# A table lookup and the expert mixture that uses it, run as one stream over column tiles, with every chunk weighted on VectorE

**Profiler page.** The page is one execution under the profiler, slowest core; times in us unless marked ns, Lnnn a source line. Parts: engine busy times, 40 slices in busy tenths (PEclk is TensorE's granted clock), DMA queues, the critical chain, the costliest instruction groups (busy, mean ns, idle before and its releaser), DMA issues. The chain is left out here.

```text
span 1721.6 us, 26407 instructions
## 1 busy us (share of the span) xinstructions
PE 1424.6 (83%) x9904; PEld 842.8 (49%) x9904; DVE 899.5 (52%) x2163; ACT 562.3 (33%) x1212; POOL 306.6 (18%) x362
## 2 busy tenths in 40 slices
PE   1988999998898768999993699743439999999998
PEld 1642677775576657877772255322323333333332
DVE  3333255555465211112212555488838878888886
ACT  0121333432220101111110100133437767676675
POOL 3610000002002663222221100214430000000000
PEclk9975589996799888999995599566659999999999
DMA  9300000000410334344441000078440000000000
GB/s 217 79 1 1 1 2 2 2 2 2 134 31 1 74 97 99 93 105 118 102 108 44 0 1 1 18 124 125 106 126 13 21 24 18 24 17 25 17 9 9
DMA packets 63241, 85.72 MB, mean 50 GB/s; under 512 B 33347, under 2 KB 51795, under 8 KB 61219
## 3 DMA queue, kind: packets, MB, share of 16 engines
q1 hardware_dynamic: 53261, 71.32, 17.6%
q0 software_dynamic: 8592, 8.65, 2.7%
q10 hardware_dynamic: 1260, 4.06, 1.0%
HBM read 65.37 MB, written 18.63 MB: 49 GB/s over the span
## 5 line engine op out<-in xcount | busy, mean ns | idle before, releaser
L1830 DVE TENSOR_TENSOR mx_hw<-mx_gelu,mx_p_w 128x436 f32<-128x436 f32 x640 | 346.9, 602 | 79.7 <-PE mx_p_w L1898 78.1
L1802 ACT ACTIVATE mx_gelu<-mx_p_h 128x436 f32<-128x436 f32 x640 | 292.5, 539 | 132.8 <-PE mx_p_h L1884 132.8
L1898 PE MATMUL mx_p_w<-mx_wts,mx_sel 96*128 96x436 bf16 x640 | 226.1, 353 | 6.3 <-DMA mx_wts<-wt 6.3
L1884 PE MATMUL mx_p_h<-zmov,w1mov 99*128 99x436 bf16 x640 | 225.0, 352 | 7.4 <-DVE mx_sel L1822 7.4
L1898 PEld LDWEIGHTS mx_p_w<-mx_wts,mx_sel 96*128 96x128 bf16 x640 | 62.3, 97 | 193.4 <-DVE mx_hw L1830 132.3
L1860 PE MATMUL mx_p_c<-mx_hw,mx_w 128*32 128x436 f32 x1280 | 149.9, 540 | 0.3 <-DVE mx_hw L1830 0.3
L1206 DVE TENSOR_TENSOR ex_hid<-ex_sg,ex_p_u 128x272 f32<-128x272 f32 x96 | 42.0, 438 | 175.4 <-ACT ex_sg L1195 175.4
L1243 PE MATMUL ex_p_y<-ex_w_d,ex_hid 128*91 128x192 f32 (+1 forms) x576 | 99.6, 333 | 31.8 <-DVE ex_yo L1211 16.5
L1236 PE MATMUL ex_p_g<-ex_xT,ex_w_gu 96*128 96x272 f32 x384 | 107.9, 405 | 8.8 <-issue 7.8
L1243 PEld LDWEIGHTS ex_p_y<-ex_w_d,ex_hid 128*91 128x91 f32 (+1 forms) x576 | 91.6, 161 | 41.2 <-DVE ex_hid L1206 22.2
L1173 POOL DMA_INDIRECT y<-ex_yo,index x48 | 72.3, 1507 | 201.8 <-DVEq L1214 151.4
(11 more groups left out here) (280 smaller groups left out, 2248.7 us busy)
## 6 DMA issues: line engine op xcount, KB each, us to landing
ex_w_gu<-in_we_gu SPq DMA_DIRECT2D x16, 1152.0 KB, 7.7
ex_w_d<-in_we_d SPq DMA_DIRECT2D x16, 576.0 KB, 9.1
mx_wts<-wt SPq DMA_DIRECT2D x40, 163.5 KB, 3.2
wt<-lk_wT SPq DMA_DIRECT2D x17, 384.0 KB, 5.3
zmov<-z_parts SPq DMA_DIRECT2D x6, 544.0 KB
w1mov<-w_parts SPq DMA_DIRECT2D x6, 512.0 KB
x<-in_pix ACTq DMA_DIRECT2D x2, 1080.0 KB, 30.6
x<-in_pix SPq DMA_DIRECT2D x2, 1080.0 KB, 35.1
```

The costliest lines, as they stand in the source:

```text
L1802: act.activation(g[m % CG][:], p_h[at % 3][:], ACT.Gelu_apprx_tanh).then_inc(s_g, 1)
L1830: dve.tensor_tensor(hw[m % 8][:], g[m % CG][:], p_w[at % 3][:], ALU.mult).then_inc(s_hw, 1)
L1884: pe.matmul(p_h[at % 3][:], w1mov[:, s, c * 128:(c + 1) * 128], zmov[:, s, cols(t)], start=True, stop=True).then_inc(s_ph, 1)
L1898: pe.matmul(p_w[at % 3][:], sel[:, c % 8, :], wts[:, 2 * s + c // 8, :], start=True, stop=True).then_inc(s_pw, 1)
```

**Old kernel.**

- median of 3 runs: 1724.44 us (1721.32 to 1728.14)
- profiled execution, its own time: 1723.45 us
- its span: 1721.6 us
- TensorE busy in the span: 1424.6 us (83%)
- VectorE busy in the span: 899.5 us (52%)
- ScalarE busy in the span: 562.3 us (33%)
- from 1200 to 1250 us (lookup): TensorE, VectorE busy, granted clock: 20.22, 41.69 of 50 us, 0.70
- from 1250 to 1300 us (end of lookup, start of mixture): 23.16, 18.66 of 50 us, 0.62
- from 1600 to 1650 us (mixture): 50.00, 40.50 of 50 us, 1.00
- mixture's multiply on VectorE, all 640: 346.9 us busy, 602 ns each
- lookup's `max` on VectorE, all 136: 18.2 us busy

**Computes.**

```python
z = jnp.einsum('nd,sdr->nsr', xf, P)
scores = jnp.einsum('nsr,smr->nsm', z, C)
topv, topi = jax.lax.top_k(scores, K)
w = jax.nn.softmax(topv, axis=-1)
sidx = jnp.arange(S)[None, :, None]
W1g, b1g, W2g, b2g = W1[sidx, topi], b1[sidx, topi], W2[sidx, topi], b2[sidx, topi]
h = jax.nn.gelu(jnp.einsum('nsr,nskrh->nskh', z, W1g) + b1g)
yl = jnp.einsum('nskh,nskhr->nskr', h, W2g) + b2g
comb = jnp.einsum('nskr,nsk->nsr', yl, w).reshape(xf.shape[0], S * R)
out = jax.nn.gelu(comb @ G1 + g1b) @ G2 + g2b
```

**Modification.** The two stages become one. Before the stream, three of the 17 token tiles are looked up; the other 14 are placed between the chunks of the mixture tiles ahead of the one that needs them, at fixed chunk numbers (`SCORES`, `MAX`, `MARK0`, ...). The column tiles are 384 wide once and 448 wide four times, the chunks still 640 and the quads 160. Hidden chunks are made in pairs in two double-bank PSUM buffers, with one gelu for a pair. `p_w` has two buffers in place of three, and `p_c` and `p_l` one bank each. The normalisation and the split of the weights are done on GpSimd, and both transposed halves are copied by ScalarE. The split of W1 and b1, with its way through DRAM, moves to the spiking stage. `SPREAD` is 0, so all four chunks of a quad are weighted on VectorE and the code under `if SPREAD` makes no instruction.

```diff
-XW, XSTEP, NX = 436, 435, 5
+XTS = [0, 384, 832, 1280, 1728, 2176]
+XW = 448
+SPREAD = 0
...
-def spikes_stage(nc, sb, ps, sem, dram, const, hT, xn):
+def spikes_stage(nc, sb, ps, sem, dram, const, hT, xn, w1mov, b2p, sel):
...
+            sp.wait_ge(s_p2, 2)
+            for j in range(3):
+                sp.dma_start(dram["w1_parts"][j], w1p[j][:]).then_inc(s_part, 16)
+                sp.dma_start(dram["b1_parts"][j], b1p[j][:]).then_inc(s_part, 16)
+            sp.wait_ge(s_part, 96)
+            for r, j in enumerate(W_PART):
+                sp.dma_start(w1mov[16 * r:16 * r + 16],
+                             dram["w1_parts"][j].rearrange("(s q) u -> q s u", q=R)).then_inc(s_move, 16)
+            sp.dma_start(w1mov[96:KZ].rearrange("p s u -> p (s u)"),
+                         dram["b1_parts"].rearrange("j a u -> j (a u)")).then_inc(s_move, 16)
+            sp.wait_ge(s_move, 112)
...
+            pool.wait_ge(s_p0, 3)
+            pool.tensor_tensor(w1[:], w1[:], w1p[0][:], ALU.subtract).then_inc(s_rest, 1)
+            pool.tensor_tensor(b1[:], b1[:], b1p[0][:], ALU.subtract).then_inc(s_rest, 1)
+            pool.tensor_tensor(b2[:], b2[:], b2p[0][:], ALU.subtract).then_inc(s_rest, 1)
+            pool.wait_ge(s_p1, 3)
+            pool.tensor_tensor(w1p[2][:], w1[:], w1p[1][:], ALU.subtract).then_inc(s_p2, 1)
+            pool.tensor_tensor(b1p[2][:], b1[:], b1p[1][:], ALU.subtract).then_inc(s_p2, 1)
+            pool.tensor_tensor(b2p[2][:], b2[:], b2p[1][:], ALU.subtract).then_inc(s_p2, 1)
...
-def lookup_stage(nc, sb, ps, sem, dram, const, xn, zmov, w1mov):
-
...
+def stream_stage(nc, sb, ps, sem, dram, const, hT, xn, space, w1mov, b2p, sel, out):
...
+    AHEAD = [-(-XTS[t + 1] // 128) for t in range(NX)]
+    FIRST = AHEAD
+    COUNT = [AHEAD[t + 1] - AHEAD[t] for t in range(NX - 1)] + [0]
+    N0 = AHEAD[0]
+    SCORES, SCORES_COPY, MAX, MARK0, MARK1, DIFF, GAP = 21, 25, 24, 26, 28, 30, 10
+    EXP, MASK, MASK_GAP = 66, 66, 2
+    NORM, R1, R2, TA, CA, TB, CB, STORE = 70, 72, 74, 77, 81, 80, 84, 84
+    MIX, OUT0, OUT1, TAIL_GAP = 8, 12, 16, 2
     with ExitStack() as st:
...
+        g = [space[:, 2 * j * XW:2 * (j + 1) * XW].rearrange("p (y w) -> p y w", y=2) for j in range(3)]
+        hw = [space[:, (6 + j) * XW:(7 + j) * XW] for j in range(8)]
...
+        p_h = [ps(st, f"st_p_h{j}", [128, 2, 512]) for j in range(2)]
+        p_w = [ps(st, f"st_p_w{j}", [128, 512]) for j in range(2)]
+        p_c = ps(st, "st_p_c", [128, 512])
+        p_l = ps(st, "st_p_l", [128, 512])
+        p_z = [p_h[j // 2][:, j % 2, 0:SL] for j in range(4)]
...
+        def by_dve(quad, x):
+
+            return PER * quad + x + 1 - (4 - PER)
+
+        def bank(i):
+
+            return (p_l, p_w[0], p_w[1])[i] if i < N0 else p_l
...
+        def due(t, m, offset, gap=GAP):
+
+            k, r = divmod(m - offset, gap)
+            return FIRST[t] + k if r == 0 and 0 <= k < COUNT[t] else None
...
+            for i in range(N0):
+                store(i)
+            all_kept(N0)
+            sp.wait_ge(s_zst, 192)
+            sp.wait_ge(s_zr, 4)
+            sp.wait_ge(s_pz, NSL)
+            weights(0, 0)
+            weights(0, 1)
+            for t in range(NX):
+                for q in range(NQ):
...
+            def exponentials(i):
+
+                act.wait_ge(s_dif, i + 1)
+                act.activation(ex[i % 4][:], ex[i % 4][:], ACT.Exp)
+                act.activation(e4[i % 4][:], e4[i % 4][:], ACT.Exp).then_inc(s_ex, 1)
...
+            def gelu(t, r):
+
+                at = NP * t + r
+                act.wait_ge(s_ph, at + 1)
+                if at >= 3:
+                    quad, odd = divmod(at - 3, 2)
+                    act.wait_ge(s_hwd, by_dve(quad, 3 if odd else 1))
+                    if SPREAD and not odd:
+                        act.wait_ge(s_hwp, quad + 1)
+                act.activation(g[at % 3][:, :, 0:width(t)], p_h[at % 2][:, :, 0:width(t)],
+                               ACT.Gelu_apprx_tanh).then_inc(s_g, 1)
+
...
+                        if m == EXP:
+                            for k in range(COUNT[t]):
+                                exponentials(FIRST[t] + k)
...
+            def maxima(i):
+
+                dve.wait_ge(s_sc, i + 1)
+                dve.memset(gate[:, 2 * (i % 4):2 * (i % 4) + 1], 0.0)
+                for s in range(SS):
+                    ins = dve.max(best[i % 4][:, s, :], ex[i % 4][:, s, :])
+                ins.then_inc(s_max, 1)
+
+            def mark(i, half):
+
+                if half == 0:
+                    dve.wait_ge(s_max, i + 1)
+                    dve.memset(best[i % 4][:, :, 4:8], -BIG).then_inc(s_blank, 1)
+                    dve.wait_ge(s_blank, i + 1)
+                    dve.memset(gate[:, 2 * (i % 4) + 1:2 * (i % 4) + 2], 0.0)
+                for s in range(4 * half, 4 * half + 4):
+                    ins = dve.match_replace(marks[i % 4][:, s, :], best[i % 4][:, s, :],
+                                            ex[i % 4][:, s, :], -BIG)
+                if half:
+                    ins.then_inc(s_mark, 1)
+
+            def mask(i):
+
+                dve.wait_ge(s_ex, i + 1)
+                dve.tensor_reduce(den[i % 4][:], e4[i % 4][:], AX, ALU.add).then_inc(s_sum, 1)
+                dve.wait_ge(s_mark, i + 1)
+                dve.wait_ge(s_sum, i + 1)
+                dve.reciprocal(den[i % 4][:], den[i % 4][:])
+                dve.scalar_tensor_tensor(ex[i % 4][:], marks[i % 4][:], -BIG, ex[i % 4][:], ALU.is_equal,
+                                         ALU.mult).then_inc(s_msk, 1)
+
...
+            def times(t, m):
+
+                quad, x = NQ * t + m // 4, m % 4
+                at = NC * t + m
+                dve.wait_ge(s_g, at // 2 + 1)
+                dve.wait_ge(s_pw, by_dve(quad, x))
+                if quad >= 2:
+                    dve.wait_ge(s_quad, quad - 1)
+                dve.tensor_tensor(hw[at % 8][:, 0:width(t)], g[at // 2 % 3][:, m % 2, 0:width(t)],
+                                  p_w[(by_dve(quad, x) - 1) % 2][:, 0:width(t)], ALU.mult).then_inc(s_hwd, 1)
+
...
+                    if m % 4 >= 4 - PER:
+                        times(t, m)
+                    if t and m == OUT0 + TAIL_GAP:
                         result(t - 1, 0)
-                    if t and m == OUT1 + 3:
+                    if t and m == OUT1 + TAIL_GAP:
                         result(t - 1, 1)
+                    i = due(t, m, MAX)
+                    if i is not None:
+                        maxima(i)
+                    i = due(t, m, MARK0)
+                    if i is not None:
+                        mark(i, 0)
+                    i = due(t, m, MARK1)
+                    if i is not None:
+                        mark(i, 1)
+                    i = due(t, m, MASK, MASK_GAP)
+                    if i is not None:
...
+            def hidden(i):
+
+                t, r = divmod(i, NP)
+                if i >= 2:
+                    pe.wait_ge(s_g, i - 1)
+                if r == 0:
+                    pe.wait_ge(s_zm[t % 2], 96 * (t // 2 + 1))
+                for y in range(2):
+                    s, c = place(2 * r + y)
+                    mm = pe.matmul(p_h[i % 2][:, y, 0:width(t)], w1mov[:, s, c * 128:(c + 1) * 128],
+                                   zmov[t % 2][:, s, 0:width(t)], start=True, stop=True)
+                mm.then_inc(s_ph, 1)
+
+            def weight(t, m):
+
+                quad, x = NQ * t + m // 4, m % 4
+                s, c = place(m)
+                k = by_dve(quad, x) - 1
                 if c == 0:
-                    if t and hg == 0:
-                        pe.wait_ge(s_comb, HG * t - 1)
-                    elif t:
-                        pe.wait_ge(s_res, KD * t)
-                    for y in range(6):
-                        for x in range(4):
-                            half = 2 * (4 * hg + x) + y % 2
-                            pe.matmul(p_c[hg][32 * x:32 * x + 32, :], b2p[y // 2][:, half, :],
-                                      wts[:, half, :], start=(y == 0), stop=False)
-                if at == 0:
-                    pe.wait_ge(s_c, 16)
-                pe.wait_ge(s_hw, 4 * at + 4)
+                    pe.wait_ge(s_wt[s], 16 * (t + 1))
+                if k >= 2:
+                    pe.wait_ge(s_hwd, k - 1)
+                pe.matmul(p_w[k % 2][:, 0:width(t)], sel[:, c % 8, :], wts[:, 2 * s + c // 8 - HB, 0:width(t)],
+                          start=True, stop=True).then_inc(s_pw, 1)
+
...
+            def quad_sum(at):
+
+                t, q = divmod(at, NQ)
+                hg, c = divmod(q, CH)
+                if q == 0 and t:
+                    pe.wait_ge(s_comb, t)
+                if c == 0:
+                    bias(t, hg)
+                pe.wait_ge(s_hwd, by_dve(at, 3))
...
+                    if m % 4 >= 4 - PER:
+                        weight(t, m)
+                    if m % 2 and at // 2 + 2 < NP * NX:
```

(260 more changed lines are left out.)

509 lines of the change are left out of this document (197 added, 312 removed).

**Effect.** New time over old: 1.0264, so slower.

The changed kernel takes 1771.12 us (median of 4 runs, 1764.72 to 1778.18) against 1726.29 us for the kernel before on the same chip: a ratio of 1.0264, 95% interval 1.0217 to 1.0311, so it is slower. The profiled execution took 1770.79 us, its span is 1768.7 us.

What follows compares the result with a forecast made beforehand. The prediction took a TensorE-VectorE loop of 2.47 us a quad to bound the mixture. It summed 1724 - 118 (head) + 118 (quads) + 44 (lookup tiles) = 1768 us, 8 times in 10 between 1700 and 1830.

Steps and rivals of the forecast that it cites:

- the sum that was put up: Whole kernel: 1724 us before, minus 118 for the head, plus 118 for quads, plus 44 for lookup tiles, 1768 us.
- the head: From lookup start to the multiplies: 171 us before; three tiles, z split and what follows take some 53, minus 118.
- the quads: Mixture stream: with two `p_w` buffers and two hidden matmuls ahead of the sum, 3.2 us each, 118 us more over 160.
- the lookup tiles: Other 14 tiles in the stream: VectorE 37 us, scores and transposes 10, exponentials 12, less 15 for overlap: 44 us.
- a loop of two engines: Mixture before: VectorE's first chunk frees `p_w`, then fourth weight matmul, sum, next weight matmul, VectorE again; repeats every 2.47 us.
- The split of W1 under the spiking stage: Spiking stage: the W1 split moved there costs nothing.
- the 15 us: Lookup tiles in the stream: 15 us taken off for tails that overlap.
- The other side: Stream: TensorE and VectorE run far enough ahead, quads stay near 2.5 us, about 1650 us; faster by over 0.5% 0.18.

**Why the prediction was right.**

The forecast was 1768 us, between 1700 and 1830; the kernel took 1771.12. The direction and the main cause were forecast. That the number came within 3 us is luck: against the sum that was put up, the head gained 9 us more and the quads cost 8 us less, the work beside the quads cost 7 us less, the lookup tiles cost 18 us more, and what stands ahead of the head was 9 us longer.

**The main cause of the slowdown is that the stream has two buffers for the spread weights where the mixture had three, and a pair of hidden matmuls ahead of every sum.** TensorE's fourth weight matmul of a quad must wait until VectorE has read the second chunk, and behind it stand the hidden pair and the sum before TensorE can make the weights that VectorE needs next. The quad went from 2.47 to 3.23 us. With the buffering of before put back (three and three, a hidden matmul per chunk) it took 2.53 us and the kernel 1691.33 us, 1.9% faster than before the change. With nothing changed but the hidden pair moved away from the sum it took 2.89 us and the kernel 1723.97 us. With a third weight buffer in part of one tile, the quads there went from 3.23 to 2.70 us.

Point by point:

- *The mixture before is bound by a loop of two engines and not by TensorE.* Not shown, and the trace speaks against it. TensorE's matmuls there start 0.19 us apart (1422.90, 1423.09, 1423.27, 1423.46), also the one that waits on VectorE, and the sum starts 0.28 us behind the last of them. The same 0.28 us stands ahead of the sum in the kernels with other buffers. So TensorE's own starts add up to the 2.47 us. The loop adds up to 2.47 us as well, with some 0.02 us to spare between the load of the fourth weights (1423.25) and their matmul. The added steps counted in full because the loop had no room left. That was not worked out, and it is the other piece of luck.
- *With two buffers and the hidden pair the loop sets the quad: 3.2 us, 118 us more over 160 quads.* Right for the quad: 3.23 us measured at 448 columns, and here TensorE does wait, 0.7 us in every quad. The first column tile is only 384 wide and its quads take 2.88 us (multiplies at 1178.33, 1181.21 and 1184.10). So 128 x 3.23 + 32 x 2.88 - 160 x 2.47 = 110 us.
- *The head, from the first copy of z to the steady multiplies, falls from 171 to some 53 us.* It fell from 170.1 to 43.4, 127 us instead of 118. The forecast gave no parts for its 53 us, so which part was reckoned too long stays open.
- *The 14 lookup tiles in the stream add 37 us on VectorE, 10 for scores and transposes and 12 for exponentials, less 15 for what overlaps: 44 us.* Too low. Without the 14 lookup tiles the stream was 62 us shorter, close to the gross sum of 59. The three terms were tested only as a sum; the 15 us were a guess that the runs do not bear out. Compared quad by quad (from the first multiply of one to that of the next) with the kernel without these tiles, some 33 us of it fall on the quads with the scores and the marking, 25 on those with the exponentials and the masking, and 5 on those behind.
- *What is left.* Of the stream's 165 us, 110 and 62 leave -7 us. That is the work beside the quads: 537 less 505.6 us in the stream without lookup tiles, 433.8 less 395.2 us in the mixture before. It was not followed further.
- *The split of W1 under the spiking stage costs nothing.* Wrong by about 5 us: from the first square of the layer norm ahead of it to that of the next, the stage went from 137.2 to 142.4 us, and took 142.1 to 142.7 us in the four other kernels that have the split there. The last section shows where. The other 3.4 of the 8.7 us were there before that stage, and kernels that are the same up to the first copy of z reach it between 1118.65 and 1126.37, so they are no cost of the change.
- *The other side: if the loop does not close, quads stay near 2.5 us and the time is about 1650 us.* The kernel with the buffering of before had such quads and came to 1691 us. What that figure missed is the price of the lookup work: a lookup tile costs 4.4 us at 3.23 us a quad and about 6.1 us at 2.53, 85 us for 14 instead of the 44. That it hides in the idle time which the longer loop leaves fits these two figures; no run shows it by itself.

PSUM is why the third buffer is missing. The Trainium skill, in "PSUM — Partial Sum Buffer", section Specifications (TRN2), gives eight banks per partition. The stream's tensors fill eight: four for the hidden pairs, two for the weights, one for the sums, one for the lookup; no run here tries a ninth. The run with single hidden banks shows that three, three, one and one is the better way to deal them out here.

**What to carry to other kernels.**

When two engines hand small tiles to and fro through PSUM, do not count busy time alone: find the buffer whose release starts the next round, walk the in-order queue from there to the next use, and add up the starts. Add up the starts of the busiest engine's own instructions too: the round takes the longer of the two sums. In the mixture before both were 2.47 us, so nothing could be added to the loop for free. Once the loop is the longer one, a buffer fewer costs one full step of the reader in every round (0.53 us here), and work that stands between the release and the next use should be moved to where no wait hangs on it (0.34 us here). Double-width buffers that save instructions on an engine with time to spare (ScalarE, 34 to 36 of 50 us busy in the mixture before) are paid for with banks that a tighter loop needs.

**What the runs showed of the hardware that was not expected.**

**GpSimd stopped VectorE for whole instructions.** In the spiking stage the split of W1 put a 128x2048 subtraction on GpSimd, beside a chain of small `tensor_tensor` operations on VectorE. Timelines of VectorE, then of GpSimd, in after:

```profile
986.55 0.55 DVE L1383 TENSOR_TENSOR const_sk_row<-const_sk_row 96x384 f32<-96x384 f32 x1
987.13 4.29 DVE L1384 TENSOR_TENSOR const_sk_row<-const_sk_row 96x384 f32<-96x384 f32 x1
991.46 2.01 DVE L1385 TENSOR_TENSOR const_sk_row<-const_sk_row 96x384 f32<-96x384 f32 x1
993.51 0.55 DVE L1386 TENSOR_TENSOR const_sk_row<-const_sk_row 96x384 f32<-96x384 f32 x1
```

```profile
986.62 4.39 POOL L1343 TENSOR_TENSOR const_w<-const_w,sk_w1p 128x2048 f32<-128x2048 f32 x1 [3.53 <-ACT b2p L1363]
990.98 0.97 POOL L1344 TENSOR_TENSOR const_b<-const_b,sk_b1p 64x256 f32<-64x256 f32 x1
991.92 1.14 POOL L1345 TENSOR_TENSOR const_b<-const_b,b2p 96x512 f32<-96x512 f32 x1
```

Operations of the same 96x384 form took 0.55 us alone (in the kernel before, all four of them) and 4.29 and 2.01 us beside GpSimd, and each of the two ends 0.41 us after a subtraction of GpSimd ends: 5.2 us in all, which is what the stage lost. The Trainium skill, in "SBUF — State Buffer", section Who interferes with whom, says that a VectorE instruction with two SBUF inputs contends with a GpSimd instruction that reads SBUF, the later one waiting for the whole instruction. The trace agrees: 4.29 us on VectorE beside 4.39 us on GpSimd. No run here moved the subtraction elsewhere.

**TensorE's granted clock fell behind lookup work that held TensorE up.** Windows of after (length, busy us of PE, PEld, DVE, ACT, POOL with instruction counts, granted clock, DMA share, GB/s) around the exponentials of three lookup tiles, which with two table loads hold ScalarE from 1344.66 to 1349.28:

```profile
1340.00:1345.00 5.00, 4.63 (x30) 1.25 (x29) 3.11 (x7) 3.10 (x4) 0.00 (x0) 1.00 0.00 0
1345.00:1350.00 5.00, 3.06 (x17) 0.67 (x14) 3.15 (x7) 4.96 (x9) 2.06 (x2) 1.00 0.00 0
1350.00:1355.00 5.00, 3.19 (x18) 0.94 (x22) 4.36 (x10) 2.74 (x4) 3.68 (x5) 0.66 0.00 2
1355.00:1360.00 5.00, 4.70 (x31) 1.37 (x24) 2.00 (x4) 0.92 (x1) 0.83 (x1) 0.66 0.01 3
1360.00:1365.00 5.00, 4.91 (x42) 1.92 (x40) 3.13 (x7) 3.55 (x4) 0.00 (x0) 1.00 0.00 0
```

TensorE waits for gelus during the burst and is busy 3.06 of 5 us. Its granted clock then falls: the means of two windows are 0.66, and from 1352 to 1358 us it is 0.50, the lower of its two levels, and VectorE waits 3.00 us for TensorE at 1358.46. The same followed the next burst (0.53 from 1480 to 1485 us). It is not the bursts alone: from 1430 to 1433 us, where the marking stands and no exponential is near, it was 0.51, after 3.61 busy of 5 us on TensorE. The means of the middle three column tiles were 0.97, 0.95 and 0.97; without the lookup in the stream these tiles stayed at 1.00. How much of a lookup tile's 4.4 us this makes was not measured by itself.
